# A graph attention layer on one core: chunk maxima and break counts gathered slice by slice beside the score, and the last scan in two pieces

## The chip, the cores and the metric

The kernel runs on 1 core of one Trainium2 chip. The metric is the device time of a run in microseconds (us). The kernel before takes 8561.87 us, the median of 3 runs (8556.70 to 8564.74).

## The reference, cut to what matters

Two graph layers run over 12500 nodes and 200000 edges with 128 features. The change lies in the second one, an attention layer with 8 heads, in its softmax over the edges of each node (`row` is the sorted source node of an edge):

```python
scores = einsum('ehd,ehd->eh', q[row], k[col]) / sqrt(16)
scores = scores + edge_emb @ eb_w.T + eb_b
seg_max = jax.ops.segment_max(scores, row, num_segments=n)
exp_scores = jnp.exp(scores - seg_max[row])
seg_sum = jax.ops.segment_sum(exp_scores, row, num_segments=n)
attn = exp_scores / (seg_sum[row] + 1e-10)
out = segment_sum(attn[..., None] * v[col], row)
```

Each score must thus have the greatest score of its own node and head subtracted before the exponential.

## The kernel before, in words

The sorted edges fill 1680 tiles of 128 slots. 16 chunks of 105 tiles each are worked side by side, so the score stage has 105 turns (`S_TURNS`), and a turn takes one tile of each chunk: 16 tiles, in 4 groups of 4.

**The score stage** (from L2090). In a turn, for each group, TensorE spreads the tiles' keys into PSUM (L2211), VectorE turns them into a one-hot tile (`one_hots`, L2279), TensorE multiplies that with the node tiles to fetch the queries (L2249), ScalarE copies these to SBUF (L2147), GpSimd multiplies them with the keys' rows that came by DMA (L2199), and VectorE sums over each head (`score`, L2287). Buffers are double, and each engine's order of instructions is written out by hand in its own `turn`, with semaphores between engines. VectorE's `turn` is: in each group the one-hot tile of the next group, then the score of the group before; in group 2 also `flag`, which marks where a new node starts. TensorE's `turn` also transposes the finished scores of the turn before into bank 6 (L2218, group 2) and multiplies the flags with a diagonal of BREAK = -1e30 into bank 5 (L2233, group 3). ScalarE copies both out into the whole-length arrays `scores_t` (L2151) and `breaks` (L2155), in which the 128 partitions are 16 chunks x 8 heads and each turn fills one slice of 128 columns, 13440 in all. The loop is `by_turns` (L2073): turns 0 and 1 written out, then a hardware loop of two turns a pass, then the rest. The breaks of the first slice come last, as they need the last one.

**The softmax stage** (from L2318) finds the running maximum within each node by scans over all 13440 columns on VectorE: a sum of the breaks (L2350), a forward scan (L2353) and a backward scan (L2355) from fresh starts, whose ends are each chunk's outcome. Five columns of these ends go through TensorE into one row (L2385), where 16 short scans (L2368, L2369) carry values from chunk to chunk. The carries come back (L2390), and a forward and a backward scan over all columns, now with the carries (L2375, L2376), leave the maximum at every slot. Then VectorE subtracts it from three quarters of the columns (L2378) and GpSimd from the rest (L2340), both after the last scan:

```python
link(v.tensor_tensor_scan(seg_max[:, ::-1], back[:, ::-1], scores_t[:, ::-1], BREAK, ALU.add, ALU.max))
```

is L2355, a scan of the state `max(state + break, score)`. The next stage (from L2404) starts when all engines are through.

Of the kernel before, what the change touches and what calls it, by code (L numbers as in the profile page):

```python
# [8 lines left out]
P = 128  # L9
# [84 lines left out]
def gnn(nc, x, src, dst, attr, w1, b1, w2, b2, gamma, beta, bn_mean, bn_var,  # L94
# [14 lines left out]
    with whole:  # L109
# [52 lines left out]
        region_c = sb("region_c", [P, CHUNK_LEN // 2 + 1])  # L162

# [1926 lines left out]
        with ExitStack() as ph:  # L2090
# [16 lines left out]
            flags = tmp("flags", [P, TURN, HEADS], BF16)  # L2107
            lows_ring = tmp("lows_ring", [P, 2, GROUPS, GROUP], BF16)
# [21 lines left out]
            @block.scalar  # L2130
            def _(act):
                def lows(i, b, m, j):
                    act.wait_ge(k_in[b][j], m * 16 + 16)
                    need(act, spread, (i - 2) * GROUPS + j + 1)
                    here = k_rows[:, b, j, :, LO_AT:LO_AT + 1].rearrange("p m a -> p (m a)")
                    act.copy(lows_ring[:, b, j, :], here).then_inc(lows_kept, 1)
                    act.copy(lo_turns[:, bass.ds(i * TURN + TURN + j * GROUP, GROUP)], here).then_inc(lows_in_order, 1)

                def place_bias(i, b, j):
                    need(act, scored, i * GROUPS + j - 1)  # L2140
                    act.copy(terms[:, j % 2, :, :, HEAD_DIM:TERMS].rearrange("p m h a -> p m (h a)"),
                             k_rows[:, b, j, :, BIAS_AT:BIAS_AT + HEADS]).then_inc(bias_placed, 1)

                def keep_q(g, b):
                    act.wait_ge(q_ready, g + 1)
                    need(act, product, g - 1)
                    act.copy(q_sb[:, b, :], bank[2 + b][:, :]).then_inc(q_kept, 1)  # L2147

                def keep_scores(i):
                    act.wait_ge(moved, i + 1)  # L2150
                    act.copy(scores_t[:, bass.ds(i * P, P)], bank[6][:, 0:P]).then_inc(kept_s, 1)  # L2151

                def keep_breaks(i, count):
                    act.wait_ge(b_moved, count)
                    act.copy(breaks[:, bass.ds(i * P, P)], bank[5][:, 0:P]).then_inc(kept_b, 1)  # L2155

                def turn(i, b, m):
                    for j in range(GROUPS):
                        if j < 2:
                            lows(i, b, m, j + 2)  # L2160
                        elif not static_turn(i, S_TURNS - 1):
                            lows(i + 1, 1 - b, m + b, j - 2)
                        keep_q(i * GROUPS + j, j % 2)
                        place_bias(i, b, j)
                        if j == 3 and not static_turn(i, 0):
                            keep_scores(i - 1)
                        if j == 3 and not static_turn(i, 0, 1):
                            keep_breaks(i - 1, i - 1)
# [5 lines left out]
                keep_breaks(S_TURNS - 1, S_TURNS - 1)  # L2174
                keep_breaks(0, S_TURNS)
# [30 lines left out]
            def _(pe):  # L2206
# [66 lines left out]
            def _(dve):  # L2273
# [21 lines left out]

                def turn(i, b, m):
                    for j in range(GROUPS):
# [4 lines left out]
                        elif not static_turn(i, 0):  # L2302
                            score(i - 1, 1 - b, GROUPS - 1)
                        if j == 2 and not static_turn(i, 0, 1):
                            flag(i - 1)

# [7 lines left out]
                one_hots(0, 0)  # L2314
                by_turns(dve, turn)
                score(S_TURNS - 1, 0, GROUPS - 1)
                flag(S_TURNS - 1)
                flag(S_TURNS)  # L2318

        with ExitStack() as ph:  # L2320
# [3 lines left out]
            step, ends_ready, rows_ready, carry_ready, carried, largest = (  # L2324
                sem(n) for n in ("step", "ends_ready", "rows_ready", "carry_ready", "carried", "largest"))
            ends = tmp("ends", [P, 6])
            carry_row = tmp("carry_row", [1, 6, P])
# [10 lines left out]
            def _(pool):  # L2338
                pool.wait_ge(largest, 1)
# [3 lines left out]
            def _(dve):  # L2343
                v = nc.vector
                link = Chain(dve, step)

# [11 lines left out]
                dve.wait_ge(ends_ready, 1)  # L2358
                link(v.tensor_copy(carry_row[:, 0:4, :].rearrange("p a b -> p (a b)"), bank[0][0:1, 0:4 * P]))
                link(v.tensor_copy(carry_row[:, 4, :], bank[1][0:1, 0:P]))  # L2360
                link(v.memset(carry_out[:, :, :], BREAK))
# [3 lines left out]
                link(v.tensor_tensor(carry_row[:, 1, :], carry_row[:, 1, :], carry_row[:, 2, :], ALU.add))  # L2365
                link(v.tensor_tensor(carry_row[:, 4, :], carry_row[:, 4, :], carry_row[:, 2, :], ALU.add))
                for h in range(HEADS):
                    v.tensor_tensor_scan(into[:, 0, h, 1:], by_head[:, 0, h, :], by_head[:, 3, h, :], BREAK, ALU.add, ALU.max)  # L2368
                    link(v.tensor_tensor_scan(into[:, 1, h, 0:CHUNKS][:, ::-1], by_head[:, 1, h, ::-1], by_head[:, 4, h, ::-1],  # L2369
                                              BREAK, ALU.add, ALU.max))  # L2370
                v.tensor_copy(carry_row[:, 5, :], carry_row[:, 4, :]).then_inc(carry_ready, 1)
# [4 lines left out]
                v.tensor_tensor_scan(seg_max[:, ::-1], back[:, ::-1], seg_max[:, ::-1], carry[:, 1:2], ALU.add, ALU.max).then_inc(largest, 1)  # L2376
                dve.wait_ge(largest, 1)
                v.tensor_tensor(scores_t[:, 0:BY_VECTOR], scores_t[:, 0:BY_VECTOR], seg_max[:, 0:BY_VECTOR], ALU.subtract)  # L2378

            @block.tensor  # L2380
            def _(pe):
                t = nc.tensor
                pe.wait_ge(ends_ready, 1)
                for n in range(5):
                    last = t.matmul(bank[n // 4][0:1, (n % 4) * P:(n % 4 + 1) * P], ends[:, n:n + 1], ident[:, :], start=True, stop=True)  # L2385
# [310 lines left out]
```

## Time and profile before

| | |
|---|---|
| median of 3 runs | 8561.87 us |
| the profiled execution, its own time | 8560.05 us |
| its span, from the first to the last instruction | 8558.5 us |
| busy in the span: TensorE, VectorE, ScalarE, GpSimd | 6217.9, 5479.3, 2626.9, 6014.2 us |
| granted TensorE clock, mean over the span | 0.863 |

In the rows below, times are microseconds from the start of the span. DVE is VectorE, ACT ScalarE, POOL GpSimd, PE TensorE's matmuls, PEld its weight loads; L2199 is line 2199 of the kernel. A row of the timeline gives the start, the duration, the engine, the line, the operation, the tile written and those read, the shape, how many instructions are merged in it, and in brackets how long the engine was idle before it and what released it. Instructions on one engine can overlap by some hundredths. In the row of a line the durations are in ns.

### The profile page before, as it was taken

To read this page: it belongs to the slowest core of one execution; us is meant where nothing else is said; L and a number is where in the kernel's file an instruction comes from. 1 tells how busy PE (TensorE), PEld (TensorE's weight loads), DVE (VectorE), ACT (ScalarE), POOL (GpSimd) and SP (SyncE) were. 2 spreads that over 40 slices of the span, in tenths; PEclk is the share of its full clock that TensorE was granted. 3 is DMA by queue.
4 is the path that set the end of the run, shared out by engine and by line. 5 is a ranking of instruction groups with operands and counts; after the bars stand their busy time and mean duration, and the time that the engine had idled before them with its cause. 6 is when DMAs were issued, how large, how long until landed. Compare 5 with 4: busy or idle time off the path is not lost. (4 is left out here: it accounts for less than half of the span.)

```text
span 8558.5 us, 194335 instructions
## 1 busy us (share of the span) xinstructions
PE 6217.9 (73%) x37588; PEld 5045.6 (59%) x37589; DVE 5479.3 (64%) x15628; ACT 2626.9 (31%) x9114; POOL 6014.2 (70%) x6621
## 2 busy tenths in 40 slices
PE   6678888888856888888884565556656578854776
PEld 5555555655546777777774344444444467743665
DVE  7644444444446777888885655555555568888887
ACT  7411111111123344444441100000000045535887
POOL 5477777777766777777777577777777757744665
PEclk9688888889977888888896778888888899987999
DMA  1133343443424222222222333333333366633665
GB/s 49 44 103 104 104 107 105 108 107 107 110 63 122 56 58 58 57 56 57 57 57 60 105 113 114 113 113 114 113 113 114 113 176 167 167 98 101 165 164 146
DMA packets 1054607, 868.50 MB, mean 101 GB/s; under 512 B 188164, under 2 KB 948808, under 8 KB 1054554
## 3 DMA queue, kind: packets, MB, share of 16 engines
q0 software_dynamic: 177856, 431.47, 16.8%
q1 hardware_dynamic: 655770, 325.89, 14.6%
q10 hardware_dynamic: 220928, 110.57, 4.4%
q8 instruction: 16, 0.26, 0.0%
q14 instruction: 37, 0.30, 0.0%
HBM read 578.04 MB, written 287.84 MB: 101 GB/s over the span
## 5 line engine op out<-in xcount | busy, mean ns | idle before, releaser
L1575 POOL DMA_INDIRECT spmm_rows<-h_table,spmm_index_ring x3136 | 3117.7, 994 | 1031.6 <-issue 882.3
L1674 PE MATMUL bank<-spmm_rows,spmm_hot 128*128 x6660 | 1599.6, 332 | 733.5 <-SPq L1550 522.5
L1674 PEld LDWEIGHTS bank<-spmm_rows,spmm_hot 128*128 128x128 f32 x6660 | 1255.2, 226 | 1206.3 <-issue 1203.8
L2008 POOL DMA_INDIRECT kv_sorted<-expand_payload,expand_where_ring x1568 | 1503.5, 959 | 498.2 <-issue 422.1
L2029 PE MATMUL bank<-region_ab,expand_hot_t 128*128 x3336 | 1094.5, 485 | 797.9 <-DVE expand_hot_t L2046 797.6
L2062 DVE SCALAR_TENSOR_TENSOR expand_payload<-expand_payload,region_c,bank 128x256 f32 x1668 | 799.7, 479 | 899.8 <-SPq L1970 604.9
L2029 PEld LDWEIGHTS bank<-region_ab,expand_hot_t 128*128 128x128 f32 x3336 | 774.2, 244 | 973.5 <-issue 848.2
L1615 DVE TENSOR_TENSOR region_ab<-region_ab,bank 128x128 f32 x3330 | 946.1, 284 | 207.3 <-DVE region_ab L1615 205.0
L1607 DVE TENSOR_TENSOR spmm_hot<-iota_bf,lo_slots 128x512 f32<-128x512 bf16 x834 | 575.2, 690 | 641.0 <-PE bank L1674 593.3
L858 ACT COPY spmm_beside_next_slot<-bank 128x98 f32<-128x98 f32 x1568 | 378.8, 242 | 1179.2 <-PE bank L821 1141.9
L2199 POOL TENSOR_TENSOR score_terms<-score_q_sb,score_k_rows 128x512 f32<-128x512 f32 x420 | 528.7, 1269 | 240.3 <-ACT score_q_sb L2147 205.8
L776 DVE CUSTOM_DVE_ANT_0 spmm_beside_junk<-bank,spmm_beside_hot_hi 128x98 f32<-128x98 f32 x1568 | 481.8, 327 | 332.4 <-PE bank L830 326.4
L525 PE MATMUL bank<-spmm_beside_upto,spmm_beside_highs 128*98 128x128 bf16 x1568 | 676.3, 431 | 0.7 <-DVE spmm_beside_upto L498 0.7
L829 PE MATMUL bank<-spmm_beside_next_slot,spmm_beside_lo_t 128*128 128x98 f32 x3136 | 668.9, 298 | 0.0
L649 ACT COPY spmm_beside_attr_t<-bank 128x512 f32<-128x512 f32 x392 | 229.8, 586 | 1368.9 <-PE bank L688 1368.9
L829 PEld LDWEIGHTS bank<-spmm_beside_next_slot,spmm_beside_lo_t 128*128 128x128 f32 x3136 | 619.6, 226 | 15.0
L2531 PE MATMUL bank<-mix_mixed,mix_hot 128*128 128x136 f32 x3360 | 489.3, 299 | 174.3 <-DVE region_ab L2495 161.7
L2434 POOL TENSOR_TENSOR mix_mixed<-mix_mixed 128x512 f32<-128x512 f32 x420 | 436.6, 1061 | 232.7 <-ACT mix_mixed L2449 154.2
L2531 PEld LDWEIGHTS bank<-mix_mixed,mix_hot 128*128 128x128 f32 x3360 | 439.5, 189 | 225.7 <-DVE region_ab L2495 200.2
L821 PE MATMUL bank<-spmm_beside_hot_hi,spmm_beside_hot_lo 128*128 128x98 bf16 x1568 | 537.0, 342 | 7.1 <-issue 0.2
L830 PE MATMUL bank<-spmm_beside_hot_hi,spmm_beside_earlier 128*128 128x98 bf16 x1568 | 533.5, 340 | 0.0
L1991 ACT COPY expand_where_ring<-region_c 128x8 int32 x196 | 38.7, 197 | 1519.0 <-SPq L1970 1508.9
(355 smaller groups left out, 11878.2 us busy)
## 6 DMA issues: line engine op xcount, KB each, us to landing
score_k_rows<-kv_sorted SPq DMA_DIRECT2D x420, 288.0 KB
mix_mixed<-kv_sorted SPq DMA_DIRECT2D x420, 256.0 KB
spmm_beside_attr_sb<-in_edge_attr_dram ACTq DMA_DIRECT2D x390, 256.0 KB
spmm_rows<-h_table,spmm_index_ring POOLq DMA_INDIRECT x3136
kv_sorted<-expand_payload,expand_where_ring POOLq DMA_INDIRECT x1568
kv_sorted<-spmm_beside_blank SPq DMA_DIRECT2D x1, 15232.0 KB
kv_sorted<-spmm_beside_blank SPq DMA_DIRECT2D x98, 136.0 KB
h_table<-region_ab SPq DMA_DIRECT2D x28, 448.0 KB, 3.0
```

Source lines behind the costliest of these rows:

```text
L525: counted = nc.tensor.matmul(bank[0][0:NT, 0:P], self.highs[:, h, :, j], self.upto[:, h, :, j], start=False, stop=False)
L821: t.matmul(self.running[:, 0:NT], self.hot(self.hot_lo, k, P), high, start=False, stop=True, skip_group_check=True).then_inc(self.counted, 1)
L829: t.matmul(self.found_at(k), self.lo_t[:, k // 2 % self.PAIRS, at], self.next_slot[:, k % self.NEXTS, :], start=True, stop=False)
L830: last = t.matmul(self.found_at(k), self.earlier[:, k // 2 % 2, at], high, start=False, stop=True)
L1575: nc.gpsimd.indirect_dma_start(rows[:, k, :], None, table, bass.IndirectOffsetOnAxis(ap=index_ring[:, h, k % HALF:k % HALF + 1], axis=0)). ...
L1607: nc.vector.tensor_tensor(hot[:, b % HOT_GROUPS, :, :], iota_bf[:, :].unsqueeze(1).to_broadcast([P, HOTS, P]), lo_slots[:, bass.ds(g * HOT ...
L1615: nc.vector.tensor_tensor(here, here, sums_of(k % TURN), ALU.add).then_inc(added, 1)
L1674: last = nc.tensor.matmul(sums_of(k), hot[:, k // HOTS % HOT_GROUPS, k % HOTS, :], tile_of(rows, place[k % HALF]), start=True, stop=True)
L2008: nc.gpsimd.indirect_dma_start(kv_sorted, bass.IndirectOffsetOnAxis(ap=where_ring[:, h, k % HALF:k % HALF + 1], axis=0), payload[:, k, 0:R ...
L2029: last = nc.tensor.matmul(into, hot_t[:, j % 2, m * P:(m + 1) * P], tile_of(kv_nodes, node[m]), start=True, stop=True)
L2062: v.scalar_tensor_tensor(here, here, same_window[:, bass.ds(t, 1)], made_here, ALU.mult, ALU.add).then_inc(joined, 1)
L2531: last = nc.tensor.matmul(bank[k % RING][:, stream * W:(stream + 1) * W], hot[:, b, c, :], mixed[:, b, c, :], start=True, stop=True)
```

## The change

In the score stage VectorE now runs, for each slice two turns old, a forward scan, a backward scan from the banks, a sum of the breaks and a copy of the two scans' ends, at four places of its `turn`. ScalarE keeps a second copy of each slice's breaks, and TensorE waits for the slice's scans before it reuses bank 6. Two left-over slices, and the first one, follow after the loop. In the softmax stage scans over 105 slice ends take the place of the sum and of the two scans with fresh starts; three columns instead of five go through TensorE; and the last backward scan comes in two pieces, the right 5/14 of the columns first, after which GpSimd subtracts there while VectorE scans the rest and subtracts there itself. The diff, cut:

```diff
+        slice_breaks, slice_ends = sb("slice_breaks", [P, S_TURNS]), sb("slice_ends", [P, S_TURNS, 2])
...
+            runs = tmp("runs", [P, 2, 2 * P])
+            last_breaks = tmp("last_breaks", [P, 2, P], BF16)
...
-                def keep_breaks(i, count):
+                def keep_breaks(i, count, b):
                     act.wait_ge(b_moved, count)
+                    if b is not None:
+                        need(act, slices_run, 2 * (count - 1))
+                        act.copy(last_breaks[:, b, :], bank[5][:, 0:P])
                     act.copy(breaks[:, bass.ds(i * P, P)], bank[5][:, 0:P]).then_inc(kept_b, 1)
...
+                g.memset(last_breaks[:, 0, :], 0.0).then_inc(run_ready, 1)
...
                     need(pe, kept_s, i)
+                    need(pe, slices_run, 2 * i)
                     nc.tensor.transpose(bank[6][:, 0:P], scores[:, b, :, :].rearrange("p c h -> p (c h)"), ident[:, :]).then_inc(moved, 1)
...
+                def of_slice(region, n):
+                    return region[:, bass.ds(n * P, P)]
+
+                def run_forward(n, b, earlier, breaks_kept):
+
+                    dve.wait_ge(kept_s, n + 1)
+                    need(dve, kept_b, breaks_kept)
+                    need(dve, ends_taken, earlier)
+                    v.tensor_tensor_scan(runs[:, b, 0:P], of_slice(breaks, n), of_slice(scores_t, n), BREAK, ALU.add, ALU.max).then_inc(slices_run, 1)
+
+                def run_back(b, slice_scores, slice_breaks_now):
+
+                    v.tensor_tensor_scan(runs[:, b, P:2 * P][:, ::-1], slice_scores[:, ::-1], slice_breaks_now[:, ::-1], BREAK,
+                                         ALU.max, ALU.add).then_inc(slices_run, 1)
+
+                def run_back_of_banks(n, b):
+
+                    dve.wait_ge(moved, n + 1)
+                    run_back(b, bank[6][:, 0:P], last_breaks[:, b, :])
+
+                def take_breaks(n):
+                    v.tensor_reduce(slice_breaks[:, bass.ds(n, 1)], of_slice(breaks, n), AX.X, ALU.add)
+
+                def take_ends(n, b, earlier):
+
+                    dve.wait_ge(slices_run, earlier * 2 + 2)
+                    v.tensor_copy(slice_ends[:, bass.ds(n, 1), :].rearrange("p n e -> p (n e)"), runs[:, b, P - 1:P + 1]).then_inc(ends_taken, 1)
+
                 def turn(i, b, m):
                     for j in range(GROUPS):
...
+                        if j == 0 and not static_turn(i, 0, 1):
+                            run_forward(i - 2, b, i - 2, i - 2)
+                        if j == 1 and not static_turn(i, 0, 1):
+                            run_back_of_banks(i - 2, b)
                         if j == 2 and not static_turn(i, 0, 1):
                             flag(i - 1)
+                        if j == 3 and not static_turn(i, 0, 1):
+                            take_breaks(i - 2)
+                            take_ends(i - 2, b, i - 2)
...
                 flag(S_TURNS - 1)
+                run_rest(S_TURNS - 2, 1)
                 flag(S_TURNS)
+                run_rest(S_TURNS - 1, 0)
+                run_first_slice()
...
-            BY_VECTOR = CHUNK_LEN * 3 // 4
+            BY_VECTOR = CHUNK_LEN * 9 // 14
...
-                pool.wait_ge(largest, 1)
+                pool.wait_ge(right_done, 1)
                 nc.gpsimd.tensor_tensor(scores_t[:, BY_VECTOR:], scores_t[:, BY_VECTOR:], seg_max[:, BY_VECTOR:], ALU.subtract)
...
-                link(v.tensor_reduce(ends[:, 0:1], body, AX.X, ALU.add))
-                link(v.tensor_copy(ends[:, 2:3], breaks[:, 0:1]))
-                link(v.tensor_tensor(ends[:, 1:2], ends[:, 0:1], ends[:, 2:3], ALU.subtract))
-                link(v.tensor_tensor_scan(seg_max, body, scores_t, BREAK, ALU.add, ALU.max))
-                link(v.tensor_copy(ends[:, 3:4], seg_max[:, CHUNK_LEN - 1:CHUNK_LEN]))
-                link(v.tensor_tensor_scan(seg_max[:, ::-1], back[:, ::-1], scores_t[:, ::-1], BREAK, ALU.add, ALU.max))
-                v.tensor_copy(ends[:, 4:5], seg_max[:, 0:1]).then_inc(ends_ready, 1)
+                v.tensor_tensor_scan(runs[:, 0, :], slice_breaks[:, :], of_ends(0), BREAK, ALU.add, ALU.max)
+                v.tensor_tensor_scan(runs[:, 1, ::-1], slice_breaks[:, ::-1], of_ends(1)[:, ::-1], BREAK, ALU.add, ALU.max)
+                link(v.tensor_reduce(ends[:, 0:1], slice_breaks[:, :], AX.X, ALU.add))
+                v.tensor_copy(ends[:, 1:2], runs[:, 0, S_TURNS - 1:S_TURNS])
+                v.tensor_copy(ends[:, 2:3], runs[:, 1, 0:1]).then_inc(ends_ready, 1)
+                link(v.memset(carry_out[:, :, :], BREAK))
...
-                v.tensor_tensor_scan(seg_max[:, ::-1], back[:, ::-1], seg_max[:, ::-1], carry[:, 1:2], ALU.add, ALU.max).then_inc(largest, 1)
+                left, right = slice(0, BY_VECTOR), slice(BY_VECTOR, CHUNK_LEN)
+                v.tensor_tensor_scan(seg_max[:, right][:, ::-1], back[:, right][:, ::-1], seg_max[:, right][:, ::-1],
+                                     carry[:, 1:2], ALU.add, ALU.max).then_inc(right_done, 1)
+                dve.wait_ge(right_done, 1)
+                v.tensor_tensor_scan(seg_max[:, left][:, ::-1], back[:, left][:, ::-1], seg_max[:, left][:, ::-1],
+                                     seg_max[:, BY_VECTOR:BY_VECTOR + 1], ALU.add, ALU.max).then_inc(largest, 1)
                 dve.wait_ge(largest, 1)
-                v.tensor_tensor(scores_t[:, 0:BY_VECTOR], scores_t[:, 0:BY_VECTOR], seg_max[:, 0:BY_VECTOR], ALU.subtract)
+                v.tensor_tensor(scores_t[:, left], scores_t[:, left], seg_max[:, left], ALU.subtract)
```

## Rows read from the trace of the kernel before

**Rows 1.** Windows, 50 us of the score stage: busy us of each engine, clock, DMA.

```profile
core 0: us, PE busy (x) PEld busy (x) DVE busy (x) ACT busy (x) POOL busy (x), PEclk, DMA share, GB/s
7150.00:7200.00 50.00, 42.43 (x377) 36.76 (x377) 40.18 (x66) 27.65 (x129) 35.67 (x29) 1.00 0.67 168
```

**Rows 2.** Timeline of VectorE in the softmax stage.

```profile
7628.25 14.15 DVE L2350 TENSOR_REDUCE soft_ends<-region_c 128x1 f32<-128x13440 bf16 x1
...
7671.20 28.16 DVE L2355 TENSOR_TENSOR_SCAN region_ab<-region_c,region_ab 128x13440 f32<-128x13440 bf16 x1
...
7703.98 0.18 DVE L2368 TENSOR_TENSOR_SCAN soft_carry_out<-soft_carry_row 1x16 f32<-1x16 f32 x1
7704.08 0.17 DVE L2369 TENSOR_TENSOR_SCAN soft_carry_out<-soft_carry_row 1x16 f32<-1x16 f32 x1
...
7706.46 0.21 DVE L2371 COPY soft_carry_row<-soft_carry_row 1x128 f32<-1x128 f32 x1
...
7707.98 28.22 DVE L2375 TENSOR_TENSOR_SCAN region_ab<-region_c,soft_carry,region_ab 128x13440 f32<-128x13440 bf16 x1
7736.23 28.22 DVE L2376 TENSOR_TENSOR_SCAN region_ab<-region_c,soft_carry,region_ab 128x13440 f32<-128x13440 bf16 x1
7764.48 10.66 DVE L2378 TENSOR_TENSOR region_ab<-region_ab 128x10080 f32<-128x10080 f32 x1
```

**Rows 3.** Timeline of GpSimd at the end of the softmax stage.

```profile
7764.53 17.73 POOL L2340 TENSOR_TENSOR region_ab<-region_ab 128x3360 f32<-128x3360 f32 x1 [139.81 <-DVE region_ab L2376]
```

**Rows 4.** Timeline of one turn of the score stage, with its neighbours' ends.

```profile
7180.36 1.15 PE L2249 MATMUL bank<-region_ab,score_hot_t 128*128 x8
...
7185.20 1.15 PE L2249 MATMUL bank<-region_ab,score_hot_t 128*128 x8
...
7187.23 1.15 PE L2249 MATMUL bank<-region_ab,score_hot_t 128*128 x8
...
7188.49 0.59 ACT L2147 COPY score_q_sb<-bank 128x512 f32<-128x512 f32 x1 [0.87 <-PE bank L2249]
...
7189.23 2.50 POOL L2199 TENSOR_TENSOR score_terms<-score_q_sb,score_k_rows 128x512 f32<-128x512 f32 x2 [0.91 <-DVE score_scores L2287]
...
7190.40 1.15 PE L2249 MATMUL bank<-region_ab,score_hot_t 128*128 x8
7190.53 0.72 DVE L2287 TENSOR_REDUCE score_scores<-score_terms 128x32 f32<-128x544 f32 x1 [0.80 <-POOL score_terms L2199]
7191.17 0.74 DVE L2279 TENSOR_SCALAR score_hot_t<-bank,iota_p 128x512 f32<-128x512 f32 x1
...
7192.06 1.15 PE L2249 MATMUL bank<-region_ab,score_hot_t 128*128 x8 [0.17 <-DVE score_hot_t L2279]
...
7193.56 0.72 DVE L2287 TENSOR_REDUCE score_scores<-score_terms 128x32 f32<-128x544 f32 x1 [0.16 <-POOL score_terms L2199]
...
7193.91 1.27 POOL L2199 TENSOR_TENSOR score_terms<-score_q_sb,score_k_rows 128x512 f32<-128x512 f32 x1 [0.39 <-ACT score_q_sb L2147]
...
7194.45 1.15 PE L2249 MATMUL bank<-region_ab,score_hot_t 128*128 x8
7194.56 0.75 DVE L2279 TENSOR_SCALAR score_hot_t<-bank,iota_p 128x512 f32<-128x512 f32 x1 [0.28 <-PE bank L2211]
```

**Rows 5.** Line L1799 by itself, then timelines of an earlier and of the last stage.

```profile
L1799 DVE TENSOR_SCALAR qkv_mean<-qkv_mean x14: 172/537/541, 4676.3 to 4749.4; 128x7 f32<-128x7 f32 x14
...
4675.13 1.68 POOL L1876 TENSOR_TENSOR region_ab<-region_ab,dinv  x1
...
4676.33 0.51 DVE L1799 TENSOR_SCALAR qkv_mean<-qkv_mean 128x7 f32<-128x7 f32 x1
...
8476.87 1.61 POOL L2606 TENSOR_TENSOR fin_rows<-region_ab,fin_rec 128x128 f32 x4 [0.17 <-PE bank L2658]
...
8477.66 0.36 DVE L1729 TENSOR_TENSOR fin_halves_apart<-fin_stats 128x7 f32<-128x7 f32 x1
```

More of the change, by code:

```diff
@@ L2303, in turn, with run_rest, run_first_slice @@
                             score(i - 1, 1 - b, GROUPS - 1)
+                        if j == 0 and not static_turn(i, 0, 1):
+                            run_forward(i - 2, b, i - 2, i - 2)
+                        if j == 1 and not static_turn(i, 0, 1):
+                            run_back_of_banks(i - 2, b)
                         if j == 2 and not static_turn(i, 0, 1):
                             flag(i - 1)
+                        if j == 3 and not static_turn(i, 0, 1):
+                            take_breaks(i - 2)
+                            take_ends(i - 2, b, i - 2)
+                def run_rest(n, b):
+                    run_forward(n, b, n, n)
+                    run_back_of_banks(n, b)
+                    take_breaks(n)
+                    take_ends(n, b, n)
+                def run_first_slice():
+                    run_forward(0, 1, S_TURNS, S_TURNS)
+                    run_back(1, of_slice(scores_t, 0), of_slice(breaks, 0))
+                    take_breaks(0)
+                    take_ends(0, 1, S_TURNS)
                 v.tensor_copy(node_at.rearrange("p (t c) -> p t c", c=CHUNKS), node_s.rearrange("p (c t) -> p t c", c=CHUNKS)).then_inc(nodes_placed, 1)
@@ L2323, in gnn @@
             tmp = lambda n, s, d=F32: ph.enter_context(nc.sbuf_tensor(f"soft_{n}", s, d))
[L2324 to L2327, printed above, removed]
+            step, ends_ready, rows_ready, carry_ready, carried, right_done, largest = (
+                sem(n) for n in ("step", "ends_ready", "rows_ready", "carry_ready", "carried", "right_done", "largest"))
+            runs = tmp("runs", [P, 2, S_TURNS])
+            ends = tmp("ends", [P, 3])
+            carry_row = tmp("carry_row", [1, 4, P])
             carry_out = tmp("carry_out", [1, 2, P + HEADS])
             carry = tmp("carry", [P, 2])
-            BY_VECTOR = CHUNK_LEN * 3 // 4
+            BY_VECTOR = CHUNK_LEN * 9 // 14
             block = ph.enter_context(nc.Block())
@@ L2360, in _ @@
-                link(v.tensor_copy(carry_row[:, 4, :], bank[1][0:1, 0:P]))
-                link(v.memset(carry_out[:, :, :], BREAK))
+                link(v.tensor_copy(carry_row[:, 0:3, :].rearrange("p a b -> p (a b)"), bank[0][0:1, 0:3 * P]))
                 by_head = carry_row[:, :, :].rearrange("p a (c h) -> p a h c", h=HEADS)
                 into = carry_out[:, :, :].rearrange("p a (c h) -> p a h c", h=HEADS)
-                link(v.tensor_tensor(carry_row[:, 1, :], carry_row[:, 1, :], carry_row[:, 2, :], ALU.add))
@@ L2366, in _ @@
-                link(v.tensor_tensor(carry_row[:, 4, :], carry_row[:, 4, :], carry_row[:, 2, :], ALU.add))
                 for h in range(HEADS):
[L2368 to L2371, printed above, removed]
+                    v.tensor_tensor_scan(into[:, 0, h, 1:], by_head[:, 0, h, :], by_head[:, 1, h, :], BREAK, ALU.add, ALU.max)
@@ L2372, in _ @@
+                    v.tensor_tensor_scan(into[:, 1, h, 0:CHUNKS][:, ::-1], by_head[:, 0, h, ::-1], by_head[:, 2, h, ::-1],
+                                         BREAK, ALU.add, ALU.max)
+                v.tensor_copy(carry_row[:, 3, :], carry_row[:, 0, :]).then_inc(carry_ready, 1)
                 dve.wait_ge(carried, 1)
@@ L2383, in _ @@
                 pe.wait_ge(ends_ready, 1)
-                for n in range(5):
-                    last = t.matmul(bank[n // 4][0:1, (n % 4) * P:(n % 4 + 1) * P], ends[:, n:n + 1], ident[:, :], start=True, stop=True)
+                for n in range(3):
+                    last = t.matmul(bank[0][0:1, n * P:(n + 1) * P], ends[:, n:n + 1], ident[:, :], start=True, stop=True)
                 last.then_inc(rows_ready, 1)
```

11 lines of the change are left out of this document (6 added, 5 removed).

## The prediction

> **What bounds the kernel now.** I read the windows first, to find the two stages that the change touches; then VectorE's timeline of the softmax stage, where the work to be removed lies; then the timeline of one turn of the score stage, where it is put; and last two rows from other stages, for what two engines do to each other.
>
> In the score stage VectorE and TensorE are busy about 40 and 42 us of each 50, GpSimd 36, and the granted clock is 1.00 [rows 1]: TensorE is at its upper level and no engine has much to spare. In the softmax stage VectorE works nearly alone. Every step waits for the one before: a sum over 13440 elements, two scans of 28.16 us from fresh starts (one of them shown), a hand-over through TensorE, two carried scans of 28.22 us, and a subtraction shared with GpSimd [rows 2]. GpSimd's part starts with VectorE's and ends last, at 7782.26 [rows 3].
>
> A turn of the score stage is bound by a chain and not by one engine. Call the four query products of a turn q0 to q3 (TensorE, L2249), GpSimd's multiplications p0 to p3 (L2199), VectorE's one-hot tiles hot0 to hot3 (L2279). From q0 the chain runs through ScalarE's copy, p0, VectorE's reduction score0, hot3 and q3, which starts 4.83 after q0; q3 then leads to the next q0, 2.39 later over the loop's back edge and 2.03 later over the other edge [rows 4]. The rest of TensorE's work (q1, q2) fits below this chain. Two turns take 4.84 + 2.03 + 4.83 + 2.39 = 14.09 us. Whatever enters VectorE's order between score0 and hot3, or delays p0, lengthens the turn.
>
> **The removed work.** From the start of the sum (7628.25) to the end of the second fresh scan (7671.20 + 28.16 = 7699.36) 71.1 us go [rows 2]. In their place stand two scans of 105 elements, a sum of 105 and small copies. A 13440 scan gives 2.095 ns an element, and 16 elements take 0.18, so the fixed part is about 0.14 [rows 2]. Two scans of 0.36, 0.25 for the sum and some 0.3 for copies are 1.3: **-69.8 us**. The carry, now 8.62 us (7699.36 to 7707.98), loses two additions, a copy, two matmuls and a memset that moves ahead of the wait; at the 0.2 to 0.4 of a small linked step I take **-1.5**, between 0 and -3.
>
> **The tail in two pieces.** GpSimd's 3360 elements took 17.73 us, starting 0.05 after VectorE's 10.66 us subtraction [rows 2, 3]. A GpSimd multiplication runs 0.40 for 128 elements in the last stage [rows 5] and a product 1.27 for 512 [rows 4], so 17.73 is not GpSimd's own pace. 17.73 - 10.66 = 7.07, or 2.10 ns an element, is: GpSimd stood still until VectorE's instruction was done. The scan, like that subtraction, reads two SBUF tensors, so I expect the same beside it. Right piece 4800 x 2.10 ns = 10.1, left piece 8640 x 2.10 = 18.1, VectorE's subtraction 8640 x 1.057 = 9.1, GpSimd's 4800 x 2.10 = 10.1, in a row 47.4 whichever goes first; before, 7736.23 to 7782.26 is 46.0. **+1.4**; were they truly beside each other, 10.1 + 18.1 + 9.1 = 37.3, or -8.7.
>
> **The end of the score stage** gets three slices more (two left over, and the first again), four instructions each: 3 x 1.05 us and hand-overs through TensorE and ScalarE, part of which the last flags cover: **+2.5**, between 1 and 5.
>
> **The added work in a turn**, 103 times. VectorE gets a forward scan behind score3 of the turn before; a backward scan behind score0; a sum of breaks and a copy of two elements behind score2. At 0.14 + 128 x 2.095 ns a scan is busy 0.41. Neighbours overlap by 0.08 (0.18 busy, the next 0.10 later [rows 2]), so its pitch is 0.33, for the backward scan 0.39, as hot3's 0.74 for 512 elements from PSUM leaves a fixed 0.20 [rows 4]; at most 0.74, such a whole pass. ScalarE's extra copy lies in its idle time ahead of keeping q (0.87 [rows 4]) and I cost it at nothing; without that cover it would cost 0.2 a turn. TensorE's new wait, ahead of moving scores, holds the next spread and q3 behind it; the backward scan is done before q2 leaves TensorE, so it costs nothing. GpSimd's memset before the loop is 0 to 0.2 in all. No DMA is added.
>
> What decides is not the busy time but GpSimd. In an earlier stage a VectorE tensor_scalar of 7 elements takes 0.17 at best and 0.54 mostly; the one shown began at 4676.33 while a GpSimd operation ran to 4676.81, and ended 0.03 after that. In the last stage a 7 element subtraction of two SBUF tensors took 0.36 inside a run of GpSimd's operations [rows 5]. VectorE waited for GpSimd there, while the score reduction of one SBUF tensor at 7190.53 is not held by the product beside it [rows 4]. The loop before holds no VectorE instruction of the first two kinds; the change puts in two: the forward scan (two SBUF tensors) and the copy of two elements.
>
> No row shows a copy beside GpSimd. Between free and held to the end of a product I take held: the nearest row is the 7 element tensor_scalar, which like the copy reads and writes a few words of SBUF and was held. An SBUF copy of 128 elements needs only 0.21 [rows 2], less than 0.14 + 128 x 1.057 ns = 0.28, so copies do not run in the plain way of the subtraction. *The Trainium skill, "SBUF — State Buffer", Who interferes with whom, says that copies and tensor_scalars that enter a two-port mode, and VectorE instructions with two SBUF inputs against GpSimd reads, block GpSimd or are blocked for a whole instruction; "VectorE: DVE Perf Modes", Mode 2×_2P, lets an SBUF copy with an even count into that mode. No row shows it for a copy; by this rule the sum is the one below, without it the first rival's.*
>
> The walk, from q0's start. p3 of the turn before starts 1.85 after q3 and ends 3.12 after it, which is 0.73 after q0 over the long edge and 1.09 over the short one [rows 4]. score2 starts 1.50 after q3; 0.64 and 0.2 later, at 2.34, the copy finds p3 running and waits till 3.12. So hot1 starts at 0.78 or 1.14 and not at 0.11. After hot1 (pitch 0.66) and score3 (0.64) the forward scan comes at 2.08 or 2.44. p0 has started at 2.00 and runs to 3.27, and the scan waits for it. Then scan 0.33, hot2 0.66, score0 0.64, backward scan 0.39, hot3 0.74 and 0.15 to q3: 3.27 + 2.91 = 6.18. TensorE's own path agrees: q2 can start 0.15 after hot2's end, at 4.49, and q3 came at most 1.66 after q2. 6.18 - 4.83 = 1.35 a turn, **+139 us**. What is late next repeats the pattern: p3 again starts 1.85 after q3, and the copy again falls into it.
>
> Sum: -69.8 - 1.5 + 1.4 + 2.5 + 139 = **+71.6**, on the profiled execution's 8560.05: 8631.7. That execution lies 1.8 below the median of the three runs, which I leave out.
> Its own bounds: if over the long edge the forward scan just beats p0 (2.08 against 2.00 is close), p0 ends at 3.68 and q3 starts at 5.62; the mean is then 1.07 a turn, and 8603. With the backward scan at 0.74 it is 36 more: 8668.
>
> **The rivals.**
> *The copy is free* (for it: two elements, none shown held; against: the 7 element row). hot1 stays at 0.11, the forward scan starts at 1.41 or 1.76, in GpSimd's gap ahead of p0, and ends at 1.82 or 2.17, so p0 is 0.17 late at most. score0 at 3.30 or 3.47, and 1.92 more to q3: 5.22 or 5.39, +0.47 a turn, +48. Sum -19: 8541, faster. It decides at whether the forward scan starts before p0 at 2.00.
> *The copy is free but the scan's three waits make it 0.24 late*, so it misses p0 over the short edge alone: (1.35 + 0.38)/2 = 0.87 a turn, +89; 8582.
> *Scans and GpSimd run beside each other*: the tail gives -8.7 and a turn costs 0.38, +39. Sum -38.5: 8521. Rows 3 and 5 speak against it, but for subtractions; a scan takes two of their paces an element and none is shown beside GpSimd.
> That the last scan's second piece hides nothing of GpSimd, against its description, is already part of all cases but the last.
>
> **How the numbers follow.** Forecast 0.58, free copy 0.20, late scan 0.10, no blocking of scans 0.12. 0.2% (17 us) is about what a measurement tells from no change. Faster: the last case and 0.12 of the free copy, which lies near the bound, 0.24. Slower: the forecast and 0.07 of the late scan, 0.65; the rest 0.11. The range takes in the free copy and the forecast's upper bound, 8535 to 8670; outside are the last case and 0.06 above. The forecast's own range is 8603 to 8668.
>
> **What would show it.** In the profile after: the flags of two neighbouring turns 8.4 us apart (7.05 before); the copy of two elements near 0.9 us busy and not 0.16, ending with p3; the forward scan 1.2 to 1.6 and not 0.41, the backward scan near 0.47; products still 1.27. In the softmax stage about 71 us less until the last scans, then GpSimd's 4800 elements near 28 or 37 us with the left scan in them. I am wrong if the copy and the forward scan keep their short times, if GpSimd's subtraction ends within the left scan, or if the granted clock of the score stage falls from 1.00, which I have not priced.

## The result, and the profile after

The changed kernel takes 8571.62 us (median of 19 runs, 8556.41 to 8581.67), the kernel before 8561.87 us beside it (19 runs). The ratio is 1.0014, with a 95% interval of 1.0008 to 1.0020: slower by 7 to 17 us, where 71.6 were forecast. The profiled execution took 8567.35 us, its span 8565.8.

Three rows of the timeline of after border the stages: the spread with which TensorE's steady work in the score stage begins, once the node tiles have come by DMA (a first spread stands 23 us ahead of it), VectorE's first instruction of the softmax stage, and its first of the stage that follows.

```profile
6866.81 0.59 PE L2219 MATMUL bank<-ident_bf,score_lows_ring 128*128 128x128 bf16 x4 [22.77 <-DMA region_ab<-q_table]
...
7706.31 0.06 DVE L2410 MEMSET region_c<- 128x1 uint32 x1 [0.96 <-PEq L76]
...
7791.36 7.42 DVE L2531 MEMSET region_ab<- 128x8840 f32 x1 [2.62 <-issue]
```

The same three rows before stand at 6883.52, 7628.15 and 7784.90. The score stage went from 744.63 to 839.50 us (+94.9: the loop with its way in +92.3, its end +2.6), the softmax stage from 156.75 to 85.05 (-71.7).

The lines of the two instructions that the prediction turned on, and the backward scan beside them (durations in ns, least/median/most):

```profile
L2331 DVE COPY slice_ends<-score_runs x106: 154/690/1080, 6889.1 to 7705.2; 128x2 f32 x102, 128x2 f32<-128x2 f32 x4
...
L2313 DVE TENSOR_TENSOR_SCAN score_runs<-region_c,region_ab x106: 405/996/1248, 6883.6 to 7704.4; 128x128 f32 x102, 128x128 f32<-128x128 bf16 x4
...
L2317 DVE TENSOR_TENSOR_SCAN score_runs<-bank,score_last_breaks x105: 396/407/414, 6885.8 to 7703.6; 128x128 f32<-128x128 f32 x105
```

The copy of two elements was held (0.69 in the median, 0.15 at best). The backward scan never was. The forward scan was held in part of the turns: of the 103 in the turns, 38 took 0.41 us, 51 about 1.23 and 14 nearly 1.0.

Two neighbouring turns, which answer to [rows 4]; the first follows the short edge, the second the long one:

```profile
7206.13 1.27 POOL L2207 TENSOR_TENSOR score_terms<-score_q_sb,score_k_rows 128x512 f32<-128x512 f32 x1 [0.25 <-ACT score_q_sb L2151]
...
7206.31 1.15 PE L2258 MATMUL bank<-region_ab,score_hot_t 128*128 x8
7206.75 0.68 DVE L2331 COPY slice_ends<-score_runs 128x2 f32 x1
7207.34 0.74 DVE L2288 TENSOR_SCALAR score_hot_t<-bank,iota_p 128x512 f32<-128x512 f32 x1
...
7208.00 0.70 DVE L2296 TENSOR_REDUCE score_scores<-score_terms 128x32 f32<-128x544 f32 x1
...
7208.31 1.27 POOL L2207 TENSOR_TENSOR score_terms<-score_q_sb,score_k_rows 128x512 f32<-128x512 f32 x1 [0.91 <-ACT score_q_sb L2151]
7208.63 1.23 DVE L2313 TENSOR_TENSOR_SCAN score_runs<-region_c,region_ab 128x128 f32 x1
...
7209.78 0.72 DVE L2288 TENSOR_SCALAR score_hot_t<-bank,iota_p 128x512 f32<-128x512 f32 x1
...
7210.43 0.70 DVE L2296 TENSOR_REDUCE score_scores<-score_terms 128x32 f32<-128x544 f32 x1
...
7211.05 0.41 DVE L2317 TENSOR_TENSOR_SCAN score_runs<-bank,score_last_breaks 128x128 f32<-128x128 f32 x1
7211.38 0.72 DVE L2288 TENSOR_SCALAR score_hot_t<-bank,iota_p 128x512 f32<-128x512 f32 x1
...
7214.11 1.27 POOL L2207 TENSOR_TENSOR score_terms<-score_q_sb,score_k_rows 128x512 f32<-128x512 f32 x1 [0.33 <-ACT score_q_sb L2151]
...
7214.64 0.76 DVE L2331 COPY slice_ends<-score_runs 128x2 f32 x1
7214.65 1.15 PE L2258 MATMUL bank<-region_ab,score_hot_t 128*128 x8
7215.31 0.74 DVE L2288 TENSOR_SCALAR score_hot_t<-bank,iota_p 128x512 f32<-128x512 f32 x1
...
7216.60 0.41 DVE L2313 TENSOR_TENSOR_SCAN score_runs<-region_c,region_ab 128x128 f32 x1
7216.65 1.42 POOL L2207 TENSOR_TENSOR score_terms<-score_q_sb,score_k_rows 128x512 f32<-128x512 f32 x1 [1.28 <-ACT score_q_sb L2151]
...
7218.10 0.72 DVE L2296 TENSOR_REDUCE score_scores<-score_terms 128x32 f32<-128x544 f32 x1 [0.45 <-POOL score_terms L2207]
...
7219.95 1.15 PE L2258 MATMUL bank<-region_ab,score_hot_t 128*128 x8
```

In both turns the copy starts while p3 runs and ends within 0.05 of p3's end. In the first turn p0 starts at 7208.31, the forward scan 0.32 later, and the scan lasts until 0.28 after p0's end; q3 comes 5.94 after q0, at 7212.25. In the second the scan starts 0.05 ahead of p0 and takes its bare 0.41. There it is p0 that waits (1.42 instead of 1.27), and q3 comes 5.30 after q0. The back edges are as before. So a pair of turns takes 15.67 us instead of 14.09.

Windows as in [rows 1] of this stretch and of two shorter ones within a turn that took 8.5 us, then three q products of that turn, and what followed them:

```profile
7150.00:7200.00 50.00, 40.27 (x332) 34.10 (x332) 46.22 (x83) 25.75 (x121) 32.30 (x26) 0.97 0.56 146
...
7035.00:7037.00 2.00, 1.84 (x9) 1.83 (x10) 2.00 (x5) 0.00 (x0) 0.86 (x1) 0.60 0.55 147
7037.00:7039.00 2.00, 2.00 (x14) 1.95 (x12) 1.18 (x3) 0.89 (x4) 1.26 (x1) 0.55 0.59 147
```

```profile
7032.73 1.15 PE L2258 MATMUL bank<-region_ab,score_hot_t 128*128 x8 [0.55 <-DVE score_hot_t L2288]
...
7035.16 1.88 PE L2258 MATMUL bank<-region_ab,score_hot_t 128*128 x8 [0.17 <-DVE score_hot_t L2288]
...
7037.47 1.75 PE L2258 MATMUL bank<-region_ab,score_hot_t 128*128 x8
```

```profile
7039.87 0.16 DVE L2331 COPY slice_ends<-score_runs 128x2 f32 x1
...
7041.31 1.27 POOL L2207 TENSOR_TENSOR score_terms<-score_q_sb,score_k_rows 128x512 f32<-128x512 f32 x1
...
7041.86 0.99 DVE L2313 TENSOR_TENSOR_SCAN score_runs<-region_c,region_ab 128x128 f32 x1
```

Against [rows 1] TensorE is busy 40.3 instead of 42.4 of the 50 us, VectorE 46.2 instead of 40.2, and the clock is 0.97 instead of 1.00. In 14 turns 8.5 us pass from flag to flag, where the others take 7.7 and 8.0 by turns, each in the place of a 7.7. In the one shown two products took 1.75 and 1.88 instead of 1.15, where the granted clock was 0.60 and 0.55, so mostly at the lower level of 1.2 GHz. Ahead of them TensorE had sat idle for one-hot tiles (0.55 and 0.17 in the rows), but as long in the first turn above (0.55 and 0.16), which has no drop.

The slow products make p3 late. The copy then starts 0.05 ahead of p3 and takes its bare 0.16, but score3 has to wait for p3, and the next forward scan, over the long edge, comes 0.55 behind p0 and is held: these are the 14 scans of nearly 1.0 us. From q0 to q0 the turn with the slow products is 0.19 longer than its like (8.53 instead of 8.34), the turn behind it 0.60 (7.93 instead of 7.33).

The tail, which answers to [rows 2, 3]:

```profile
7740.96 10.22 DVE L2434 TENSOR_TENSOR_SCAN region_ab<-region_c,soft_carry,region_ab 128x4800 f32<-128x4800 bf16 x1
7751.22 28.34 DVE L2437 TENSOR_TENSOR_SCAN region_ab<-region_c,region_ab 128x8640 f32<-128x8640 bf16 x1
7751.26 10.28 POOL L2402 TENSOR_TENSOR region_ab<-region_ab 128x4800 f32<-128x4800 f32 x1 [50.95 <-DVE region_ab L2434]
7779.59 9.16 DVE L2440 TENSOR_TENSOR region_ab<-region_ab 128x8640 f32<-128x8640 f32 x1
```

GpSimd's subtraction took its own 10.28 us, and the left scan stood still for just that long: 28.34 = 18.1 + 10.2. The tail lasts 47.8 us (7740.96 to 7788.75) against 46.0.

### The profile page after: what moved, and what is told of

Same layout as the page of the kernel before. It is cut to its first block and busy times, and to the rows that moved or that the text cites. A ratio compares the mean times of both kernels' runs of the same rounds, so it can differ in the third digit from the quotient of the medians.

```text
span 8565.8 us, 195624 instructions
## 1 busy us (share of the span) xinstructions
PE 6260.3 (73%) x37584; PEld 5064.6 (59%) x37585; DVE 5579.9 (65%) x16048; ACT 2634.3 (31%) x9218; POOL 6016.9 (70%) x6622
## 5 line engine op out<-in xcount | busy, mean ns | idle before, releaser
L2258 PE MATMUL bank<-region_ab,score_hot_t 128*128 x3360 | 504.0, 295 | 57.4 <-DVE score_hot_t L2288 50.7
```

## The experiments

Each edit is against the changed kernel, e6's against the one before. Ratios are to the kernel before on the same chip. The stage and the medians of copy and scan are those of the profiled execution; the score stage took 744.63 us before and 839.50 after.

| run | median us | ratio [95%] | score stage us | copy, forward scan: median ns |
|---|---|---|---|---|
| e1_ends_by_reduce | 8511.32 | 0.9945 [0.9932, 0.9959] | 779.46 | 145, 415 |
| e2_forward_from_bank | 8516.91 | 0.9954 [0.9941, 0.9968] | 788.52 | 452, 403 |
| e3_both | 8509.65 | 0.9945 [0.9931, 0.9959] | 779.75 | 145, 410 |
| e4_tail_all_vector | 8563.46 | 1.0011 [1.0002, 1.0020] | 836.01 | 690, 990 |
| e5_back_early | 8495.18 | 0.9927 [0.9914, 0.9941] | 758.71 | 146, 410 |
| e6_split_alone | 8554.84 | 0.9996 [0.9987, 1.0005] | 744.26 | none |
| e7_all | 8486.41 | 0.9920 [0.9906, 0.9934] | 758.87 | 145, 410 |
| e8_copy_moved | 8516.67 | 0.9954 [0.9940, 0.9967] | 780.02 | 157, 415 |
| e9_scan_later | 8568.68 | 1.0013 [1.0004, 1.0022] | 835.09 | 46 of 103 scans short |
| e10_scan_first | 8525.62 | 0.9961 [0.9947, 0.9974] | 788.38 | 454, 408 |
| e11_scan_much_later | 8576.80 | 1.0025 [1.0015, 1.0036] | 843.79 | 761, 652 |
| e12_two_sums_first | 8589.89 | one execution, before 8561.91 | 862.46 | 756, 852 |
| e13_one_sum_first | 8601.69 | the same | 862.56 | 756, 1046 |
| e14_memset_alone | 8532.97 | the same | 793.29 | 544, 354 |

**Is it the copy, and does it hold the forward scan up?** e1 takes the ends by a reduction over an axis of length 1, e2 lets the forward scan read one operand from PSUM, e3 does both.

```diff
-v.tensor_copy(slice_ends..., runs[:, b, P - 1:P + 1])
+v.tensor_reduce(slice_ends..., runs[:, b, P - 1:P + 1].unsqueeze(2), AX.X, ALU.max)      # e1, e3
-v.tensor_tensor_scan(runs[:, b, 0:P], of_slice(breaks, n), of_slice(scores_t, n), ...)
+v.tensor_tensor_scan(runs[:, b, 0:P], last_breaks[:, b, :], bank[6][:, 0:P], ...)        # e2, e3
```

> The copy of the two scan ends is done by VectorE's tensor_reduce over an axis of one element, an instruction that no trace here shows held by GpSimd. Theory (the copy is held to the end of a product, and makes the forward scan late for its gap): the new instruction stays near 0.2 us, the forward scan is 0.41 us in every turn, a turn takes about 7.4 us (7.84 with the change, 7.05 before), and the loop gives back 30 to 42 us: about 8535. Rival (the added instructions cost by their own time on the chain, the holds only fill idle time): the work is the same, so 8572 as with the change.

> The forward scan reads the scores from bank 6 in PSUM and the breaks from last_breaks, so one SBUF tensor in place of two; the copy stays. Theory: the copy is still held near 0.7 us, the forward scan is 0.41 us in every turn although it now runs beside p0, a turn takes about 7.5 us, 27 us less than with the change: about 8544. If only a scan of two SBUF tensors that comes late cost anything and not the copy, a turn takes 7.4 us as in the run without the copy's hold: about 8535. Rival (the work itself costs): 8572.

> Both edits: ends by tensor_reduce, forward scan from the bank. Theory: no held instruction is left; what stays is the backward scan's 0.33 us between score0 and hot3, a turn of about 7.4 us, some 42 us less than with the change: about 8530, below the kernel before. Rival (the work itself costs): 8572.

```profile
L2331 DVE TENSOR_REDUCE slice_ends<-score_runs x106: 141/145/150, 6898.6 to 7655.2; 128x2 f32 x102, 128x2 f32<-128x2 f32 x4
```

With the reduction the ends take 0.145 us in each of the 106 cases, and the forward scan is on time and free without being touched. 60 of the 95 us leave the stage (839.50 to 779.46), more than the 30 to 42 expected. e3 adds nothing to e1: the scan's two SBUF operands cost nothing once it is early. e2, where the copy is still held, gives 51 back, by the scan alone, where 27 were expected. The two costs do not add up, since the late copy is what makes the scan late.

**The same copy and the same scan, at other places.** e8 puts the copy between hot0 and score2; e10 puts the forward scan ahead of score3.

```diff
+                        if j == 0 ...:
+                            run_forward(i - 2, b, i - 2, i - 2)                          # e10: ahead of score3
+                        if j == 3 ...:
+                            take_ends(i - 2, b, i - 2)                                   # e8: ahead of score2
                         if j > 0:
                             score(i, b, j - 1)
...
-                        if j == 0 ...:
-                            run_forward(i - 2, b, i - 2, i - 2)                          # e10
...
                             take_breaks(i - 2)
-                            take_ends(i - 2, b, i - 2)                                   # e8
```

> The change with the same copy of two elements one place earlier, between hot0 and score2 and not behind score2. Theory (the copy costs only because it meets p3 and what stands behind it comes late): at its new place p2 is nearly done and p3 not yet begun, the copy takes 0.16 to 0.4 us, the forward scan 0.41, a turn about 7.4 us, near the time of e1, a ratio of about 0.995. Rival (a copy of this kind costs wherever it stands in the loop): the time of the change, a ratio of 1.001.

> The change with the forward scan one place earlier, ahead of score3 and not behind it; the copy stays where it is and is held. Theory: the scan starts at 1.3 or 1.7 us after q0, ahead of p0 at 2.0 in both kinds of turn, and takes 0.41 us in all; hot1 is still late by the copy; q0 to q3 is 5.15 or 5.4 us, as in e2_forward_from_bank, 45 to 50 us less in the loop than with the change: a ratio of about 0.996. Rival (the hold of the copy alone sets the loop's cost): the time of the change, a ratio of 1.0014.

```profile
7205.74 1.27 POOL L2207 TENSOR_TENSOR score_terms<-score_q_sb,score_k_rows 128x512 f32<-128x512 f32 x1 [0.57 <-ACT score_q_sb L2151]
7207.06 0.16 DVE L2331 COPY slice_ends<-score_runs 128x2 f32 x1
7207.67 1.27 POOL L2207 TENSOR_TENSOR score_terms<-score_q_sb,score_k_rows 128x512 f32<-128x512 f32 x1 [0.66 <-ACT score_q_sb L2151]
```

In e8 the unchanged copy falls into a gap between two products and takes 0.16; its kernel gains what e1 gains to within 1 us of the stage. In e10 the copy stays held (0.45) but the scan is ahead of p0: 44 us over before instead of 95. So neither instruction is dear by itself; each is held for what is left of the product in which it starts. What the turn loses by a hold can be less: with the copy held by 0.3 and the scan free, e10's stage (788.38, and e2's 788.52) is 8 us over e8's, 0.08 a turn.

**The tail.** e4 puts the last scan in one piece again and lets VectorE subtract all columns; e6 has the tail in two pieces and nothing else of the change.

```diff
-pool.wait_ge(right_done, 1); nc.gpsimd.tensor_tensor(scores_t[:, BY_VECTOR:], ...)
-v.tensor_tensor_scan(seg_max[:, right]...); v.tensor_tensor_scan(seg_max[:, left]...)
-v.tensor_tensor(scores_t[:, left], scores_t[:, left], seg_max[:, left], ALU.subtract)
+v.tensor_tensor_scan(seg_max[:, ::-1], back[:, ::-1], seg_max[:, ::-1], ...)
+v.tensor_tensor(scores_t, scores_t, seg_max, ALU.subtract)
```

> The last backward scan in one piece and the whole subtraction on VectorE, GpSimd does none of it; the slice work stays as in the change. Theory (a scan and GpSimd's subtraction exclude each other, so the tail is a sum): 28.2 + 14.2 us for scan and subtraction against 47.8 us with the change, 5.3 us less: about 8566. Rival (GpSimd's part is hidden beside the left scan): VectorE takes over 5.1 us of subtraction that cost nothing, about 8577.

> The kernel before with the last scan in two pieces and GpSimd's subtraction released after the first; no slice work. Theory (scan and subtraction exclude each other): the last scans and subtractions take 47.8 us and not 46.0, a ratio of 1.0002. Rival (they run beside each other): 37.3 us, 8.7 us less, a ratio of 0.9990.

The softmax stage of e4 is 79.65 us, 5.4 below after's: GpSimd's help costs more than it gives. In the runs e4 is 1.0011, not to be told apart from after's 1.0014. e6's softmax stage is 158.48, +1.73 over before, with GpSimd first and the left scan at 28.34 as in after; 1.7 us is below what its runs can show (0.9996).

**What is left, and the best version.** e5 is e3 with the backward scan put straight behind the forward one; e7 is e5 with e4's tail.

```diff
                         if j == 0 and not static_turn(i, 0, 1):
                             run_forward(i - 2, b, i - 2, i - 2)
-                        if j == 1 and not static_turn(i, 0, 1):
                             run_back_of_banks(i - 2, b)
```

> As e3_both (no held instruction), and the backward scan moves from behind score0 to behind the forward scan, so that it stands between score3 and hot2 and no longer between score0 and hot3. Theory (what is left of the loop's cost is 0.33 us on the way from score0 to hot3): q0 to q3 falls from 5.15 to 4.83 to 4.97 us, a turn to 7.05 to 7.15, 22 to 32 us less than e3_both, 67 to 77 below the kernel before: a ratio of about 0.992. Rival (VectorE has no room, 6.4 us of work in 7.05): hot2 and q2 become late by as much, and it stays at the time of e3_both, a ratio of 0.9945.

> e5_back_early with the whole subtraction on VectorE and the last scan in one piece, as in e4. If both theories hold the two gains add: 5.3 us below e5_back_early, 72 to 82 below the kernel before, a ratio of about 0.991. If the backward scan's move gains nothing: 0.994.

The backward scan was the instruction between score0 and hot3, on the chain; in front of score0 it lies in VectorE's wait for p0. That takes 21 more us out of the stage (779.75 to 758.71). e7 beats both kernels: 8486.41 us, 0.9920.

**What decides between the forward scan and p0?** e9, e11, e12 and e13 put a short instruction on VectorE straight ahead of the forward scan, its result unread, to shift the scan's start; e14 has e11's memset with e2's scan, which does not meet GpSimd.

```diff
                         if j == 0 and not static_turn(i, 0, 1):
+                            v.memset(pause[:, :], 0.0)            # e9: 64 columns, e11 and e14: 320
+                            v.tensor_reduce(pause[:, 0:1], ident[:, :], AX.X, ALU.add)   # e13 once, e12 twice
                             run_forward(i - 2, b, i - 2, i - 2)
```

> The change with a memset of 64 unused columns (about 0.1 us) ahead of the forward scan in each turn. Theory (the forward scan beats p0 by some 0.05 us in every other turn and loses in the rest): now it comes after p0 in nearly every turn and waits to p0's end, its median stays at 1.2 us and its mean rises from 0.89 to about 1.15, both kinds of turn have 5.9 us from q0 to q3, and the loop costs 20 to 30 us more than with the change: a ratio of about 1.0040. Rival (the arrival by a few hundredths does not matter): 103 times 0.1 us at most, a ratio of 1.0014 to 1.0026, with the mean of the scan unchanged.

> Change under study, with a memset of 320 columns of a tile nobody reads put on VectorE straight ahead of the forward scan, some 0.3 to 0.4 us of VectorE's time more than in the changed kernel. It moves the scan behind the place at which GpSimd's next product begins. Theory (GpSimd's product takes the shared access to SBUF only about 0.2 us after its recorded start, so a scan that starts 0.3 after it loses and one at 0.02 wins): the forward scan is now held in nearly every turn, its median above 1.0 us and short ones of 0.41 a small minority, where the changed kernel has 40 of 102 short; both kinds of turn stand near 5.9 us from the first to the last matmul of the spread weights; the loop grows by 20 to 30 us over the changed kernel's, ratio to the kernel before about 1.004. Rival (whether the scan is held has nothing to do with the moment at which it starts): the mix of short and long scans stays as it was, and the ratio is 1.0014 to 1.003 by the memset's own time alone.

> Change under study, with two sums of 128 columns of one SBUF tensor (results that nobody reads) straight ahead of the forward scan instead of the memset of 320 columns, so that a reading instruction of much the same length stands there: some 0.4 us. Theory (GpSimd's product takes the shared access about 0.2 us after its recorded start and the scan asks for it only when it starts to read, which it can do behind a memset at once but behind a sum not): the scan starts 0.3 us or more after the product's recorded start in every turn and is held in nearly all of the 102 turns, with a median above 0.9 us and few of 0.41 or less. Rival (what counts is only that something stands ahead of the scan; or the scan asks when the instruction ahead of it starts): some 50 of 102 scans stay at 0.41 or less, as behind the memset (49 of 102), though they start 0.3 after the product.

> Change under study, with one sum of 128 columns of one SBUF tensor straight ahead of the forward scan, some 0.2 us. Theory (access taken 0.2 us after the product's recorded start, by the scan when it starts to read): over the long edge the scan starts 0.12 to 0.18 after the product's recorded start, close to the bound, and either still wins there (then about 40 of 102 are short) or loses (then nearly none); over the short edge, at 0.5, it is always held. Rival (asks when the instruction ahead of it starts): short ones in as many turns as in the changed kernel, 38 to 50.

> Change under study with the forward scan reading bank 6 and the kept breaks (as in e2: one operand in PSUM, one in SBUF) and the memset of 320 columns ahead of it. It shows whether a memset by itself holds GpSimd back. Theory (a memset takes no shared access): the first product of a turn, which starts beside the memset, still takes 1.27 us and no more, and no memset is held (0.33). Rival (the memset, and not the scan, is what kept the product waiting in the kernel with the memset of 320 columns): a product that starts within the memset takes 1.4 to 1.7 us.

e9 missed: over the long edge the scan came 0.02 after p0's recorded start and still went first; 46 of the 103 scans stayed short, where nearly none were expected to. From this I formed the theory that a product claims the shared access only some 0.2 us after its recorded start, and e11 struck it down. Timeline of e11, long edge:

```profile
7206.70 1.70 POOL L2208 TENSOR_TENSOR score_terms<-score_q_sb,score_k_rows 128x512 f32<-128x512 f32 x1 [1.28 <-ACT score_q_sb L2152]
7206.74 0.33 DVE L2343 MEMSET score_pause<- 128x320 f32 x1
7206.99 0.35 DVE L2314 TENSOR_TENSOR_SCAN score_runs<-region_c,region_ab 128x128 f32 x1
```

The scan stands 0.29 behind p0 and still goes first (49 short scans of 103), and p0 takes 1.70. The same stretch of e14, then of e13, shows that the memset is the special case:

```profile
7210.43 1.26 POOL L2208 TENSOR_TENSOR score_terms<-score_q_sb,score_k_rows 128x512 f32<-128x512 f32 x1 [1.28 <-ACT score_q_sb L2152]
7210.47 0.33 DVE L2345 MEMSET score_pause<- 128x320 f32 x1
7210.71 0.35 DVE L2316 TENSOR_TENSOR_SCAN score_runs<-score_last_breaks,bank 128x128 f32<-128x128 bf16 x1
```

```profile
7205.35 0.27 DVE L2343 TENSOR_REDUCE score_pause<-ident 128x1 f32<-128x128 f32 x1
7205.40 1.26 POOL L2208 TENSOR_TENSOR score_terms<-score_q_sb,score_k_rows 128x512 f32<-128x512 f32 x1 [1.28 <-ACT score_q_sb L2152]
7205.54 1.41 DVE L2314 TENSOR_TENSOR_SCAN score_runs<-region_c,region_ab 128x128 f32 x1
```

In e14 the product beside the memset takes 1.26: the memset alone does not hold it. In e13, behind a sum, the scan is 0.14 late and is held to p0's end (1.41), and so it is in all 103 turns, over either edge; in e12, 0.33 late, the same. So behind a reading instruction the order of the recorded starts decides: the scan goes first 0.05 ahead of p0 (after) and waits 0.14 behind it (e13; in its first such turn 0.04 behind). Behind a memset it goes first though it starts later, if the memset began 0.04 after p0; over the short edge, where e11's memset begins 0.41 after p0, it waits (0.89). That the scan asks while the memset, which reads nothing, still runs is an inference; no run shows the request itself.

## Why the prediction was right or wrong

**Right in its mechanism.** The copy is held to the end of p3, which makes hot1, score3 and the forward scan late; e1 and e8 show it from two sides. Scan and GpSimd exclude each other (the tail, e2). The two rivals with a free copy and the one without blocking are out: the copy's median is 690 ns, and the left scan stood still for the whole subtraction.

**The step that failed** is the walk's "hot1 starts at 0.78 or 1.14", a copy's hand-over too late, and with it "the forward scan comes at 2.08 or 2.44. p0 has started at 2.00". The copy does end at 0.75 and 1.12. But hot1 starts 0.09 before that recorded end, at 0.66 and 1.03, and the scan comes at 1.95 and 2.32. p0 starts at 2.00 in both turns, as forecast. So over the long edge the scan is 0.05 ahead, not 0.08 behind, and that turn went the way of the lower bound that the prediction had set beside its sum. What it did to the 139 us (103 turns of 1.35), by e13 and after:

- With the scan held in every turn and the clock at 1.00 (e13) a pair takes 16.31 us, 1.11 a turn more than before and not 1.35: **25 us** less. The sum that e13 adds lies in the scan's wait. The first turn above shows most of the difference: the held scan ends 0.28 after p0 and not 0.41, so hot2 starts 0.20 after p0's end and not 0.33, and the backward scan's pitch is 0.33, not 0.39.
- The scan first over the long edge gives 15.67 a pair, 0.79 a turn: **33 us** less. The bound had 1.07, as it made p0 wait for the whole scan and end at 3.68; it ended at 3.42, as only 0.15 was added to it.
- The other way go 14 turns of 8.5 us in the place of 7.7, about **11 us**, in a stage whose granted clock is 0.97. The prediction named a falling clock as a sign of being wrong and had no price for it. By the turn shown, a quarter of this is the slow products' own time; the rest is the next forward scan, which loses to p0 after them.

139 - 25 - 33 + 11 = 92; measured 92.3.

**The other terms.** Fresh scans and carry: -73.4 (79.83 us from the stage's start to the first carried scan before, 6.40 after) against -71.3; the carry gave 3.4 instead of 1.5. The tail: +1.8 against +1.4; which of the two would go first was left open. The end of the score stage: +2.6 against +2.5. ScalarE's second copy and TensorE's wait are small: in e7 both stand in the loop, and with all that VectorE has to do besides, a pair takes 14.33, 0.12 a turn more than before.

**What the profiles add up to, and the runs.** 94.9 - 71.7 = +23.2 us by the stages; the runs give +9.8 (7 to 17). So of the 62 us between forecast and runs 48 lie in the two stages, and 13 outside them. In the two profiles the score stage itself starts 16.7 us earlier after than before, though the code ahead of it does the same. In e6, whose code ahead is that of the kernel before, it starts at 6875.25, 8.3 earlier; in the profiles of the other thirteen kernels between 6866.68 and 6880.89. That points to scatter between executions of the stages ahead; whether a few us of it are the change's was not settled.

The Trainium skill, "SBUF — State Buffer", Who interferes with whom, says that the engine that issues first gets the pair of SBUF ports that VectorE and GpSimd share for a whole instruction and that a reduction never contends on Trainium2. The trace agrees on the second (0.145 us in all cases of e1). It agrees on the first behind reading instructions (e12, e13); behind a memset the scan went first with a start 0.29 us later (e11).

## What to carry to other kernels

A tiny instruction on VectorE can be held for what is left of the GpSimd instruction in which it starts, and make others late: place it in GpSimd's gaps, or write it in a form that is not held (here a reduction over an axis of length 1). Where two engines race for one resource by less than 0.1 us, work out both outcomes and give each its chance, and take the start of the next instruction from overlapping rows rather than from the end of the last. An added instruction belongs where its engine waits anyway, not between the chain's links.

## What the runs showed of the hardware that I had not expected

- A scan behind a memset goes ahead of a GpSimd product that began 0.29 us before it (e11), while behind a sum it waits at 0.14 (e13).
- In the tail GpSimd's subtraction went first, although the left scan's recorded start is 0.04 earlier, in after and in e6 alike (7737.84 and 7737.88); in the turns a scan 0.05 ahead went first. Recorded starts tell the order to some 0.05 us, not closer.
- The granted clock of the score stage fell from 1.00 to 0.97 although the change gives TensorE only a wait there; in e13, whose turns are longer still, it is 1.00. Why it falls in the one and not in the other was not settled.
